# Mixture-of-experts layer: which engine subtracts which up-weight piece, and what SyncE issues first in the gate stage

## The diff under test

Pieces 1, 2, 4 and 5 are subtracted by POOL, ahead of its gathers; 0, 3 and 7 stay with PE; piece 6 stays with DVE, and its subtraction comes after the owners are written. PE's wait for the rests moves from ahead of the first turn to ahead of the first up product. In the gate stage SyncE issues the gate's load and the first four pieces' loads ahead of the last rows' two stores.

```diff
-WARM_UNITS, WARM_PRODUCTS, WARM_AT_END, BY_PE = 4, (3, 4), 15, (0, 2, 3, 7)
+WARM_UNITS, WARM_PRODUCTS, WARM_AT_END = 4, (3, 4), 15
+BY_PE, BY_POOL, BY_DVE = (0, 3, 7), (1, 2, 4, 5), (6,)
...
             def _(sp):
+                sp.dma_start(gate[:, :, 0:E], io["w_gate"].rearrange("(k p) n -> p k n", p=P)).then_inc(d_gate, 16)
+                experts.load_up(sp, io, range(0, UP_PIECES // 2))
                 for name in ("rows_x", "sums"):
                     sp.dma_start(io[name][(B - 1) * S:B * S, :], X[:, B - 1, :]).then_inc(experts.stored, 16)
-                sp.dma_start(gate[:, :, 0:E], io["w_gate"].rearrange("(k p) n -> p k n", p=P)).then_inc(d_gate, 16)
-                experts.load_up(sp, io, range(0, UP_PIECES // 2))
...
-                subtract(2)
                 subtract(3)
...
                 subtract(7)
                 pe.wait_ge(s_own, 1)
-                pe.wait_ge(experts.s_lo, UP_PIECES - len(BY_PE))
-                pe.wait_ge(s_left, len(BY_PE) * PIECE * CB)
                 pe.wait_ge(s_ids, 2)
...
                 def up(u):
                     pe.wait_ge(s_xe, u.n + 1)
+                    if u.peeled and u.n == 0:
+                        pe.wait_ge(experts.s_lo, len(BY_POOL) + len(BY_DVE))
+                        pe.wait_ge(s_left, len(BY_PE) * PIECE * CB)
...
                 experts.split_high(act, 1)
                 keep(0)
-                experts.split_high(act, 2)
-                experts.split_high(act, 3)
-                keep(2)
+                for q in range(2, 5):
+                    experts.split_high(act, q)
                 keep(3)
-                for q in range(4, UP_PIECES):
+                for q in range(5, UP_PIECES):
                     experts.split_high(act, q)
                 keep(7)
...
+                for q in BY_POOL:
+                    experts.split_low(pool, q)
                 pool.wait_ge(s_ids, 2)
                 pool.wait_ge(experts.stored, experts.STORES)
...
-                experts.split_low(dve, 1)
                 dve.wait_ge(s_map, 2 * B // CHUNK)
...
                 dve.tensor_scalar(owners[:, :], owner[:, :], float(E - 1), None, ALU.min).then_inc(s_own, 1)
-                experts.split_low(dve, 4)
-                experts.split_low(dve, 5)
-                experts.split_low(dve, 6)
+                for q in BY_DVE:
+                    experts.split_low(dve, q)
```

More of the change, by code:

```diff
@@ L2073, in split_high, with split_low @@
         act.activation(self.high[:, i, e, :], self.low[:, i, e, :].bitcast(F32), ACT.Copy).then_inc(self.s_hi, 1)
-    def split_low(self, dve, q):
+    def split_low(self, eng, q):
         i, e = self.place(q)
-        dve.wait_ge(self.s_hi, q + 1)
-        dve.tensor_tensor(self.low[:, i, e, :], self.low[:, i, e, :].bitcast(F32),
+        eng.wait_ge(self.s_hi, q + 1)
+        eng.tensor_tensor(self.low[:, i, e, :], self.low[:, i, e, :].bitcast(F32),
                           self.high[:, i, e, :].bitcast(F32), ALU.subtract).then_inc(self.s_lo, 1)
```

## What the kernel has to compute

```python
x = hidden_states.reshape(-1, H)                       # 2048 rows, H = 256
logits = SOFTCAP * jnp.tanh((x @ w_gate) / SOFTCAP)
probs = jax.nn.softmax(logits, axis=-1)
_, idx = jax.lax.top_k(probs, 2)
mask = jax.nn.one_hot(idx, 8, dtype=probs.dtype).sum(-2)
weights = probs * mask
for e in range(8):                                     # I = 512
    h = silu(x @ w1[e]) * (x @ w3[e])
    out = out + h @ w2[e] * weights[:, e:e + 1]
x = layernorm(x + out)
```

## Baseline

| | |
|---|---|
| median of 3 runs | 1427.23 us (1423.76 to 1427.83) |
| the profiled execution | 1423.34 us, span 1421.6 us |
| PE, DVE, ACT, POOL busy | 93%, 76%, 66%, 64% of the span |
| gate stage | about 1157.0 to 1167.7 us |
| router and splitting of the weights | about 1167.7 to 1201.4 us |
| the 39 indirect adds (L2455) | first issued at 1214.9 us, last at 1398.0 us |
| in the chain that ended last | DMA 9% of the span, of it the adds 8%; DVE subtracting w_low (L2078) 1% |

### Profiler output for the unedited kernel

One profiled execution on the slowest core, in us unless ns is written; L12 is line 12 of the kernel. 1 busy time (PEld: TensorE's weight loads), 2 busy tenths in 40 slices (PEclk: granted clock), 3 DMA queues, 4 the chain that ended last, 5 costly groups with the idle time before them and its releaser, 6 DMA issues. The chain is left out here.

```text
span 1421.6 us, 28335 instructions
## 1 busy us (share of the span) xinstructions
PE 1319.8 (93%) x8469; PEld 1096.3 (77%) x8469; DVE 1077.4 (76%) x2576; ACT 944.5 (66%) x3180; POOL 904.3 (64%) x1093
## 2 busy tenths in 40 slices
PE   9998888895799999999999999999999977999992
PEld 4445566663499999999999999899998855889881
DVE  5898758896788888888998888888888847444443
ACT  3997547775578887888887777777777846332331
POOL 4996237774177687786887766766767832455542
PEclk9999889998999999999999999999999999999996
DMA  9321110000101002002020020010100258576764
GB/s 342 154 119 59 36 46 2 2 2 1 60 2 63 28 1 98 2 31 71 23 79 33 1 90 2 24 67 2 46 1 27 71 174 300 134 170 159 165 160 133
DMA packets 55160, 105.83 MB, mean 74 GB/s; under 512 B 5053, under 2 KB 33669, under 8 KB 52709
## 3 DMA queue, kind: packets, MB, share of 16 engines
q1 hardware_dynamic: 46100, 84.90, 17.4%
q0 software_dynamic: 7488, 10.23, 4.5%
q10 hardware_dynamic: 1424, 8.91, 1.5%
HBM read 75.58 MB, written 28.44 MB: 73 GB/s over the span
## 5 line engine op out<-in xcount | busy, mean ns | idle before, releaser
L1852 ACT ACTIVATE pr_<-ps,neg_ 128x128 f32<-128x128 f32 x512 | 181.3, 366 | 64.9 <-DVE neg_ L1987 64.9
L1869 ACT ACTIVATE y<-ps,invsm 128x128 bf16<-128x128 f32 x512 | 146.4, 369 | 61.5 <-PE ps L1767 61.3
L1922 POOL TENSOR_TENSOR rstd<-var,half 128x6 f32<-128x6 f32 x128 | 172.5, 1347 | 10.1 <-POOL var L1917 0.2
L1933 POOL TENSOR_TENSOR z<-t,m 128x512 fp32r<-128x512 f32 x128 | 148.9, 1163 | 3.3 <-DVE t L2013 3.3
L1917 POOL TENSOR_TENSOR var<-stat,deps 128x6 f32<-128x6 f32 x128 | 26.2, 205 | 182.6 <-DVE stat L1967 182.5
L1749 PEld LDWEIGHTS ps<-qkt 128*128 128x128 f32 x1024 | 134.0, 191 | 10.4 <-ACT qkt L1836 2.8
L1778 PE MATMUL ps<-phi,z 128*128 128x256 f32 x512 | 138.2, 303 | 1.2 <-POOL z L1933 1.2
L1749 PE MATMUL ps<-qkt 128*128 128x128 f32 x1024 | 135.3, 275 | 2.5 <-ACT qkt L1844 2.4
L1926 POOL TENSOR_TENSOR pr_<-pr_,rec_ 128x512 f32<-128x512 f32 x128 | 133.6, 1043 | 1.4 <-DVE rec_ L1994 1.4
L1767 PE MATMUL ps<-XT 128*128 128x256 f32 x512 | 131.8, 380 | 2.8 <-ACT XT L1860 2.8
L1778 PE MATMUL ps<-plo,z 128*128 128x256 f32 x512 | 127.2, 279 | 0.0
(11 more groups left out here) (352 smaller groups left out, 4035.0 us busy)
## 6 DMA issues: line engine op xcount, KB each, us to landing
f_w_low<-w_low SPq DMA_DIRECT2D x39, 512.0 KB, 3.7
centred<-raw_weights ACTq DMA_DIRECT2D x8, 1024.0 KB, 3.9
w_low<-w_dram SPq DMA_DIRECT2D x8, 1024.0 KB, 10.6
aw_st<-centred SPq DMA_DIRECT2D x7, 1024.0 KB, 6.0
raw_weights<-wself_dram SPq DMA_DIRECT2D x4, 1024.0 KB, 13.8
raw_weights<-wcross_dram SPq DMA_DIRECT2D x4, 1024.0 KB, 15.1
w_rest<-w_dram SPq DMA_DIRECT2D x8, 512.0 KB, 3.9
w_high<-w_top SPq DMA_DIRECT2D x8, 512.0 KB, 2.7
```

The source lines that it names most:

```text
L1852: ins = act.activation(pr[:, u.par, h, :], bS[:, h * S:(h + 1) * S], ACT.Exp, bias=neg[:, u.par, h:h + 1], accum_out=tot[:, u.par, h:h + 1])
L1869: ins = act.activation(y[:, u.par, h * S:(h + 1) * S], bO[:, h * S:(h + 1) * S], ACT.Copy, scale=invsm[:, head:head + 1])
L1922: pool.tensor_tensor(rstd[:, u.par, 0:6], v, half[:, :], ALU.pow).then_inc(s_rstd, 1)
L1933: pool.tensor_tensor(z[:, u.par, :], t[:, u.par, :], m[:, u.par, :], ALU.subtract).then_inc(s_z, 1)
```

## Forecast, written ahead of the run

The prediction took the second tile's gather as the limit once DVE was out of the way, so only moving gathers counted. Gains of 0.4 + 0.8 + 1.0 = 2.2 us gave 1425 us, range 1420.5 to 1429.5.

## Measured

The kernel now needs 1.3% more time.

The kernel after took 1445.21 us (median of 4 runs, 1444.89 to 1445.72), the kernel before 1426.82 us (4 runs): 18.4 us more, ratio 1.0134 with a 95% interval of 1.0117 to 1.0150. The profiled execution of after took 1444.89 us with a span of 1443.1 us.

The account below looks back on a forecast made before the run.

Parts of the forecast that it names:

- the strongest way to the other side: Router: POOL and DVE slow each other; 20% on POOL's 20.3 us, a tenth on the router's chain; 1430 us after gains.
- the 5.1 us counted: POOL's subtraction of one piece: four times 1.27 us, about 5.1 us, 20.3 us for all four.
- slightly quicker gathers: POOL's gathers ahead of the first tiles: slightly quicker as DVE subtracts less beside them, another 1 us gained.
- POOL would be done ahead of the ids: POOL's four pieces during the router: end near 1192 us, just ahead of the ids at 1193.4, with little slack.
- The sum behind it: POOL's four pieces: 20.3 us in all from the second split at about 1171.6, with waits for ACT in between.
- the wait of 3.01 us: PE's wait for DVE's subtractions before the first tile: should go, but the second tile's gather then becomes the limit.
- The 0.4 us for earlier ids: End of router: ids some 0.4 us sooner, without piece 1's subtraction ahead and with PE's products starting sooner.
- The gate stage's gain: Gate stage, ending with ACT's first split: that piece's load is issued about 0.8 us sooner, counted as 0.8 us.
- the gain passes to the end undiminished: From the first up product on: the chain of indirect adds carries the start to the end, so gains count fully.

Follow-up runs that it names:

- run 12: No label: "In that run 12 quarters" means 12 quarter instructions. The run: kernel after, each POOL subtraction cut into four instructions; 1440.86 us, ratio 1.0102.

## Afterwards

### Why the prediction was wrong

Forecast were 1425 us, in a range of 1420.5 to 1429.5, and "within 0.3%" with a chance of 0.76; 0.11 went to slower by more than that. Measured were 1445.2 us.

**The main cause.** POOL's four subtractions were given to it while DVE ran the router, the chain of small dependent instructions that ends in the ids. While one of these subtractions ran, every DVE instruction of the router with two operands in SBUF waited until it ended. Four router instructions of 0.29 to 0.48 us took 4.29, 4.49, 4.46 and 4.68 us: 16.6 us. With the four subtractions left out (their rests made nowhere), the kernel took 1422.7 us and the router 25.2 us instead of 45.9 us.

**The step that failed** is the price of the two engines slowing each other. The prediction named this as the strongest way to the other side, at 20% on POOL's time and a tenth on the router's chain, and priced it at 1430 us. The price treated contention as a bandwidth that two engines share in proportion. The unit is a whole instruction: 0.29 us of DVE's work waits for what is left of 4.5 us of POOL's. The router's 22.8 us to its last table instruction became 39.7 us, 74% more, while POOL's pieces took 4.51 to 4.79 us each, less than the 5.1 us counted. The Trainium skill states this rule in "SBUF — State Buffer", section "Who interferes with whom": a DVE instruction with two SBUF inputs contends with a GpSimd instruction that reads SBUF, and the second to start blocks fully. The traces agree in both halves. DVE's two-operand instructions were held beside the subtractions; with each subtraction replaced by two memsets of the same tile, which only write, they kept their 0.29 us, and the kernel took 1431.0 us.

The trace of before had signs of this that were read past, two of them direct. The kernel before, timeline, in stages ahead of the router and at the first gathers:

```profile
25.12 2.39 POOL L563 TENSOR_TENSOR XT<-hid,xin 128x1024 f32<-128x1024 f32 x1 [2.62 <-DVE hid L630]
...
26.55 1.10 DVE L779 TENSOR_TENSOR pr<-wf 128x128 f32<-128x128 f32 x1
...
400.14 1.35 POOL L1922 TENSOR_TENSOR rstd<-var,half 128x6 f32<-128x6 f32 x1
...
400.34 0.69 DVE L2013 TENSOR_TENSOR t<-y,m 128x512 f32<-128x512 bf16 x1
...
716.05 1.15 POOL L1933 TENSOR_TENSOR z<-t,m 128x512 fp32r<-128x512 f32 x1
...
716.14 1.22 DVE L1998 TENSOR_SCALAR y<-y 128x512 bf16<-128x512 bf16 x1
...
1198.01 1.90 POOL L2445 DMA_INDIRECT X<-rows_x,f_ids  x1 [0.31 <-issue]
...
1202.41 0.95 POOL L2445 DMA_INDIRECT X<-rows_x,f_ids  x1 [0.30 <-issue]
```

Both DVE rows at 26.55 and 716.14 us fit a hold. At 26.55 us a two-operand instruction of DVE took 1.10 us, where others of its kind and size take 0.29, and ended 0.14 us behind POOL's. At 716.14 us a one-operand instruction took 1.22 us, where the median of its 128 is 0.28, and ended 0.16 us behind POOL's. POOL's gathers took 1.66 to 1.90 us while DVE ran two-operand subtractions, and 0.95 us once these had ended at 1201.3 us.

The rows at 400 us show a limit. POOL's instruction there is 1.35 us long but reads only 128x6, and the two-operand DVE instruction that began 0.20 us behind it took its usual 0.69 us (the longest of its 128 took 0.70). The rule as told above would have it held; the trace decides. So not every POOL instruction with two operands holds DVE for its whole length, and what decides it wasn't tested.

The prediction used only the gathers, as a gain ("slightly quicker gathers"), and not as a sign that the same two engines would meet the other way round.

**A term that was missing: PE's clock.** While DVE was held, PE idled for 12.80 and 4.63 us, the granted clock fell to 0.50, and the last 48 table products took 10.53 us. With 20 unread products added ahead of the first two groups of table products they took 5.48 us, the ids came 3.1 us sooner behind the last table instruction, and the kernel took 1440.8 us.

**What held.** That POOL would be done ahead of the ids was right, and for the wrong reason: it ended its last piece at 1204.1 us only because ACT gave it that late, and the ids came at 1215.5 us because of POOL itself. The sum behind it, 20.3 us from 1171.6 us on, left nothing for the waits for ACT that it named; POOL waited 0.65 and 11.56 us for ACT between its pieces. That the wait of 3.01 us would not be gained, since the second tile's gather was nearly binding, was right: PE now waits 3.54 us for that gather, and the ids-to-second-turn time is 9.72 us against 9.74 us. So the 1 us added for quicker gathers wasn't there. The 0.4 us for earlier ids without piece 1's subtraction ahead of them: 0.3 us (router 25.15 us with POOL's work left out, 25.42 us before). But it came from one of its two reasons alone, PE's products starting sooner: in the kernel before DVE waited 0.25 us for the first of them, and that wait was gone. Piece 1's subtraction had cost the ids nothing, as they followed the last table instruction by 2.60 us with it ahead of them and by 2.58 us without. The gate stage's gain from the new order of SyncE's issues was under-sized at 0.8 us: in the traces the stage fell from 10.71 us to 9.07 us, and alone on the kernel before the new order took 1423.3 us against 1426.2 us, ratio 0.9977 (0.9964 to 0.9991). The first piece was issued 0.9 us sooner after the stage's start, as counted, and it also landed 0.7 us sooner after its issue (6.0 against 6.7 us). That these 0.7 us come from the two stores no longer standing ahead of it in the queue wasn't tested.

That the gain passes to the end undiminished, and so the loss as well, held: from the ids to the end of the span it is 228.45 us before, 227.64 us after and 228.44 us with POOL's work left out.

### What to carry to other kernels

Before moving work to POOL, look at what DVE runs in the same microseconds: if it is a chain of short dependent instructions over SBUF, each can wait for the rest of one large POOL instruction. Cutting POOL's instructions into quarters bounds one hold but multiplied their number (16 instead of 4): the router's last table instruction came 14.6 us later than before instead of 16.9, and the kernel took 1440.9 us, so it seems better to place the work at another time or on another engine, which no run here tried. A held instruction appears in the profile as a long busy one with no wait, so compare the same line's shortest and longest duration; and where a hold starves PE, count its clock as well.

### What the runs showed of the hardware

- Which DVE instructions a POOL instruction holds depends on what POOL does. Beside the router's subtractions (two SBUF inputs) it was TENSOR_TENSOR, SCALAR_TENSOR_TENSOR, TENSOR_TENSOR_SCAN, TENSOR_SCALAR and CAST over SBUF; beside memsets only TENSOR_SCALAR and CAST (up to 1.82 us for 0.17). TENSOR_REDUCE kept its 0.29 us beside both, and a COPY from PSUM its 0.29 us and a TENSOR_SCALAR of 128x1 its 0.15 us beside subtractions. The Trainium skill, "SBUF — State Buffer", section "Who interferes with whom", has TENSOR_SCALAR and CAST among those that can enter a two-port mode and then contend with GpSimd, and the run with memsets agrees (1.82 us for 0.17).
- Back to back, POOL and DVE took turns by instruction: with each POOL subtraction cut into quarters, 16 POOL instructions held 16 DVE instructions. In that run 12 quarters took 15.19 us, 1.27 us each, so four of them take 5.06 us where one whole piece takes 4.53 us.
- Making PE faster in one place can take the gain back: with 48 unread products added early and 20 later, POOL's last subtraction began 2.5 us sooner after the router's start, held DVE ahead of the first 16 table products instead of behind them, and the kernel took 1445.5 us, as without them.
